# Triangle attention in a four-stage kernel: scores computed twice on 32-row tiles, maxima and subtraction from PSUM, heads turned by 64-column transposes

## The reference, cut to what the change touches

The numbers here are `H = W = 56`, 8 heads of `dk = 8`; the softmax runs over j.

## Time and profile before

| | |
|---|---|
| time, median of 3 (lowest to highest) | 922.32 us (921.81 to 925.36) |
| the profiled execution, its own time | 926.47 us |
| its span, slowest core (all cores) | 924.6 us (910.8 to 924.6) |
| PE busy | 731.8 us (79%) |
| DVE busy | 588.9 us (64%) |
| ACT busy | 342.1 us (37%) |
| stretch 266.0 to 283.0 us: granted PE clock | 0.81 |
| stretch 296.0 to 326.3 us: PE, DVE busy, clock | 30.30, 16.51 us, 1.00 |
| stretch 350.5 to 382.6 us: PE, DVE busy, clock | 23.60, 32.01 us, 0.95 |
| stretch 382.6 to 424.0 us: PE, DVE busy, clock | 25.56, 41.37 us, 0.84 |
| stretch 424.0 to 466.0 us: PE, DVE busy, clock | 27.13, 41.97 us, 0.80 |

### The profile page before, as it was taken

One profiled execution on the slowest core, in us unless ns is written; L12 is line 12 of the kernel. 1 busy time (PEld: TensorE's weight loads), 2 busy tenths in 40 slices (PEclk: granted clock), 3 DMA queues, 4 the chain that ended last, 5 costly groups with the idle time before them and its releaser, 6 DMA issues. The chain is left out here.

```text
span 924.6 us, 19101 instructions; the slowest of 8 cores (910.8 to 924.6 us)
## 1 busy us (share of the span) xinstructions
PE 731.8 (79%) x8287; PEld 389.3 (42%) x8287; DVE 588.9 (64%) x845; ACT 342.1 (37%) x724; POOL 73.6 (8%) x53
## 2 busy tenths in 40 slices
PE   8999999999988987557685485778885778884377
PEld 3532333233346975455564253323333423333355
DVE  2546656666426558999988556586576486567524
ACT  2214444444445375435230243416612415621112
POOL 4000000000010100000020000013004013002200
PEclk7759999999989999977787786999998899997559
DMA  3200000000000000000000000000000000000001
GB/s 61 60 12 1 1 1 1 1 1 2 1 0 1 2 1 4 2 4 3 3 4 4 1 0 1 1 0 1 1 1 1 0 0 1 1 1 0 2 1 37
DMA packets 14726, 5.05 MB, mean 5 GB/s; under 512 B 13043, under 2 KB 14643, under 8 KB 14643
## 3 DMA queue, kind: packets, MB, share of 16 engines
q1 hardware_dynamic: 13757, 3.67, 1.8%
q10 hardware_dynamic: 886, 0.16, 0.1%
HBM read 3.02 MB, written 0.80 MB: 4 GB/s over the span
## 5 line engine op out<-in xcount | busy, mean ns | idle before, releaser
L358 DVE TENSOR_REDUCE nl_part<-nl_banks 112x1 f32<-112x448 f32 x196 | 112.5, 618 | 93.5 <-PE nl_banks L202 93.3
L329 ACT ACTIVATE nl_probs<-nl_banks 128x448 f32<-128x448 f32 (+1 forms) x175 | 85.9, 541 | 122.9 <-PE nl_banks L243 122.9
L620 PE MATMUL tri_banks<-tri_area,tri_values 128*16 128x56 f32 (+1 forms) x3584 | 66.6, 238 | 53.4 <-DVE tri_area L794 53.3
L202 PE MATMUL nl_banks<-nl_phi,nl_theta 32*112 32x448 f32 x392 | 104.7, 629 | 0.0
L234 PE MATMUL nl_banks<-nl_theta,nl_phi 32*128 32x448 f32 (+1 forms) x350 | 98.4, 615 | 0.0
L794 DVE TENSOR_TENSOR tri_area<-tri_area,tri_v2s 128x1792 f32<-128x1792 f32 x42 | 82.2, 2020 | 18.4 <-ACT tri_area L735 18.4
L257 PE MATMUL nl_banks<-nl_probs,nl_g 128*33 128x448 f32 (+1 forms) x350 | 89.1, 570 | 0.0
L620 PEld LDWEIGHTS tri_banks<-tri_area,tri_values 128*16 128x16 f32 (+1 forms) x3584 | 56.3, 106 | 65.0 <-DVE tri_area L794 45.0
L1124 PE MATMUL gat_banks<-gat_gather,nodes 128*64 128x98 f32 (+1 forms) x448 | 46.2, 357 | 28.3 <-POOL nodes L1330 14.3
L234 PEld LDWEIGHTS nl_banks<-nl_theta,nl_phi 32*128 32x128 f32 (+1 forms) x350 | 28.3, 189 | 56.2 <-ACT nl_probs L329 47.3
L1124 PEld LDWEIGHTS gat_banks<-gat_gather,nodes 128*64 128x64 f32 x448 | 28.8, 162 | 53.5 <-issue 26.5
(11 more groups left out here) (226 smaller groups left out, 1187.1 us busy)
## 6 DMA issues: line engine op xcount, KB each, us to landing
out_dram<-fft_Y SPq DMA_DIRECT2D x8, 98.0 KB
gat_wvp<-in_graph_wvp_dram SPq DMA_DIRECT2D x2, 192.0 KB
nl_x_in<-in_x_dram SPq DMA_DIRECT2D x1, 320.0 KB
nl_x_in<-in_x_dram SPq DMA_DIRECT2D x1, 304.0 KB
nl_x_in<-in_x_dram SPq DMA_DIRECT2D x2, 128.0 KB, 3.7
gat_wqk<-in_graph_wqk_dram SPq DMA_DIRECT2D x1, 256.0 KB
fft_tab<-in_dft_dram SPq DMA_DIRECT2D x1, 146.0 KB, 2.2
tri_wo<-in_L_conv_Wo_dram SPq DMA_DIRECT2D x8, 8.0 KB
```

The lines of the kernel that those rows point to most:

```text
L202: mm = pe.matmul(bank[0:TT, 0:NQ], projected[THETA][r:r + D, q:q + TT], projected[PHI][r:r + D, kc * NQ:(kc + 1) * NQ], start=True, stop=True)
L329: act.activation(probs[0:KT[m], i % 4, :], ps[0:KT[m], S_BANKS[i % 3], 0:NQ], ACT.Exp).then_inc(probs_ready, 1)
L358: dve.tensor_reduce(part[:, t, kc:kc + 1], ps[0:TT, BANK[n], 0:NQ], AX.X, ALU.max).then_inc(dve_out, 1)
L620: mm = pe.matmul(ps[32 * g:32 * g + m, 2 + 2 * (p % 2) + ii // 7, (ii % 7) * W:(ii % 7 + 1) * W], v1s[s][:, GR * ii + g, q, :], wv_[:, buf ...
```

```diff
+    DH = DK // 2
+    PITCH = 2 * DK
+    TL = 4
+    NTL = W // TL
+    T_PER = NTL // NU
+    V_BANKS, S_BANKS = (0, 1, 6, 7), (2, 3, 4, 5)
+    FIRST_T_BANKS = (0, 1, 4, 5)
+    GROUPS = H // 4
...
-        S = sb("S", [P, HH + 1, JP, W])
-        mx = sb("mx", [P, 2, W])
-        TURNED, WV = JP * W, UI * 4 * W
-        area = sb("area", [P, max(2 * TURNED + 3 * WV, HH * N)])
-        ET = area[:, 0:2 * TURNED].rearrange("p (s j l) -> p s j l", s=2, l=W)
-        V1S = 3 * H * 4 * DK
-        values = sb("values", [P, max(V1S + H * C, 2 * JP * W)])
-        v1s_ = values[:, 0:V1S]
-        v1p = values[:, V1S:V1S + H * C].rearrange("p (i c) -> p i c", c=C)
-        v2s = sb("v2s", [P, HEADS, 4, W])
+        xT = third[:, :]
+        S = sb("S", [P, HH, JP, W])
+        mx = sb("mx", [P, 2, 2, HW])
...
+        TURNED, WV = N, UI * DH * W
+        area = sb("area", [P, max(2 * TURNED + WB * WV, HH * N)])
+
+        E = area[:, 0:2 * TURNED].rearrange("p (b i l) -> p b i l", b=2, l=W)
...
+        def turned_by(p, tl):
+            return "dve" if p == 0 and tl % 2 else "act"
...
+        def t_bank(p, tl):
+            return FIRST_T_BANKS[tl % 4] if p == 0 else tl % 2
...
+                    w, r = (wk, 0) if what == "K" else (wq, C)
+                    mm = pe.matmul(pt[:, 0:CH], w[r:r + C, :], xT[r:r + C, c * CH:(c + 1) * CH], start=True, stop=True)
...
+            def score_tiles(t):
+
+                for step in range(2):
+                    for b in range(2):
+                        for s in range(2):
+                            j, r = 4 * t + 2 * b + step, 32 * (2 * b + s)
+                            mm = pe.matmul(ps[64 * s:64 * s + JP, s_bank(t, b), step * HW:(step + 1) * HW].rearrange("p (h l) -> p h l", l=W),
+                                           shifted(qT[r:r + 32, :], j, [[W, JP]]), km[r:r + 32, :, j * W:(j + 1) * W], start=True, stop=True)
+                return mm
...
-            for j in range(H):
-                n = j // 2
-                if j % 2 == 0 and n >= len(S_BANKS):
-                    e, count = s_emptied(n - len(S_BANKS))
-                    pe.wait_ge(s_by[e], count)
-                at = (j % 2) * HH * W
-                mm = pe.matmul(ps[:, S_BANKS[n % len(S_BANKS)], at:at + HH * W].rearrange("p (h l) -> p h l", l=W),
-                               shifted(qT[:, 0, :], j, [[W, 2 * JP]]), km[:, :, j * W:(j + 1) * W], start=True, stop=True)
-                if j % 2:
-                    mm.then_inc(s_mm, 1)
-            for n in range(PREP_AT["V1", 0], len(PREP)):
-                prepare(n)
-
-            def transposes(p, tjs):
-
-                pe.wait_ge(exp_done, p + 1)
-                for tj in tjs:
-                    if tj >= 2:
-                        pe.wait_ge(t_out, p * (H // 4) + tj - 1)
-                    elif p:
-                        pe.wait_ge(t_out, p * (H // 4))
-                    for m in range(4):
-                        mm = pe.transpose(ps[:, tj % 2, m * P:(m + 1) * P], shifted(S[:, slot(p), 0, :], 4 * tj + m, [[W, 2 * JP]]), ident[:, :])
+                pe.wait_ge(prep_by[e], max(prepared(n)[1] for n in range(FIRST_V) if prepared(n)[0] == e))
+            for t in range(GROUPS):
+                if t >= 2:
+                    pe.wait_ge(max_out, t - 1)
+                score_tiles(t).then_inc(max_mm, 1)
+                if ("max", t) in BESIDE:
+                    prepare(PREP_AT["V", BESIDE["max", t]])
+            for t in range(GROUPS):
+                if t < 2:
+                    pe.wait_ge(max_out, GROUPS - 1 + t)
+                else:
+                    pe.wait_ge(less_ready, t - 1)
+                score_tiles(t).then_inc(s_mm, 1)
+                if ("exp", t) in BESIDE:
+                    prepare(PREP_AT["V", BESIDE["exp", t]])
...
+            def transposes(p, tls):
+
+                if p == 0:
+                    pe.wait_ge(exp_done, GROUPS)
+                ring = len(FIRST_T_BANKS) if p == 0 else 2
+                for tl in tls:
+                    if tl >= ring:
+                        e = turned_by(p, tl - ring)
+                        pe.wait_ge(t_by[e], taken_turns(p, tl - ring, e))
+                    for m in range(TL):
+                        mm = pe.transpose(ps[0:JP, t_bank(p, tl), m * P:(m + 1) * P], shifted(S[:, slot(p), 0, :], TL * tl + m, [[W, JP]]), ident[:, :])
...
                 for hf in range(2):
-                    for s in (1, 0):
-                        for g in range(GR):
-                            src = shifted(turned(p, s)[:, 0, :], (hf * (IIS // 2) * GR + g) * W, [[GR * W, IIS // 2], [1, W]])
-                            mm = pe.matmul(ps[32 * g:32 * g + 32, 6 + hf, 0:HC], ones[:, s, :], src, start=(s == 1), stop=(s == 0))
+                    for g in range(GR):
+                        mm = pe.matmul(ps[32 * g:32 * g + 32, 6 + hf, 0:HC], ones[:, :], shifted(E[:, p % 2, 0, :], (hf * (IIS // 2) * GR + g) * W, [[GR * W, IIS // 2], [1, W]]), start=True, stop=True)
...
+                if what == "T" and e == "dve":
+                    engine.wait_ge(prep_act, prepared(n)[1])
+                    engine.tensor_copy(xT[C:2 * C, cols], xT[0:C, cols]).then_inc(x_twice, 1)
...
+        def turns_out(engine, e, p, tl):
+
+            engine.wait_ge(t_mm, p * NTL + tl + 1)
+            for s in range(2):
+                ins = plain_copy(engine, e, E[64 * s:64 * s + 64, p % 2, :, TL * tl:TL * tl + TL], ps[0:JP, t_bank(p, tl), :].rearrange("p (l s n) -> p s n l", l=TL, s=2)[:, s, 0:H, :])
+            ins.then_inc(t_by[e], 1)
...
-            def exponentials(p):
-                act.wait_ge(sub_done, p + 1)
-
-                act.activation(S[:, slot(p) + 1, 0:H, :], S[:, slot(p), 0:H, :], ACT.Exp)
-                act.activation(S[:, slot(p), 0:H, :], S[:, slot(p), 0:H, :], ACT.Exp).then_inc(exp_done, 1)
-
-            exponentials(0)
...
+            for t in range(GROUPS):
+                act.wait_ge(less_ready, t + 1)
+                act.activation(S[:, :, 4 * t:4 * t + 4, :], S[:, :, 4 * t:4 * t + 4, :], ACT.Exp).then_inc(exp_done, 1)
...
+                act.wait_ge(sum_mm, p + 1)
+                act.activation(guess[p], ps[:, 6:8, 0:HC], ACT.Ln).then_inc(log_done, 1)
+                act.wait_ge(log_done, p + 1)
+                act.activation(guess[p], guess[p], ACT.Exp, scale=-1.0).then_inc(guessed, 1)
...
-            def maxima(p):
-                dve.tensor_reduce(mx[:, p % 2, :], S[:, slot(p), 0:H, :].rearrange("q j l -> q l j"), AX.X, ALU.max).then_inc(mx_done, 1)
-
-            def less_maxima(p):
-                dve.wait_ge(mx_done, p + 1)
-                dve.tensor_tensor(S[:, slot(p), 0:H, :], S[:, slot(p), 0:H, :], mx[:, p % 2, :].unsqueeze(1).broadcast_to([P, H, W]), ALU.subtract).then_inc(sub_done, 1)
-
-            def head_sums(p):
-                dve.wait_ge(sum_mm, p + 1)
-                dve.reciprocal(rsum[p].rearrange("p (f n) -> p f n", f=2), ps[:, 6:8, 0:HC]).then_inc(rsum_done, 1)
+            def maxima():
+
+                for t in range(GROUPS):
+                    dve.wait_ge(max_mm, t + 1)
+                    if t == 0:
+                        dve.tensor_copy(mx[:, :, :, :], group(t)).then_inc(max_out, 1)
+                        continue
+                    dve.wait_ge(max_out, t)
+                    dve.tensor_tensor(mx[:, :, :, :], group(t), mx[:, :, :, :], ALU.max).then_inc(max_out, 1)
+                dve.wait_ge(max_out, GROUPS)
+                dve.tensor_tensor(mx[:, 0, :, :], mx[:, 0, :, :], mx[:, 1, :, :], ALU.max).then_inc(max_step, 1)
+                dve.wait_ge(max_step, 1)
+                dve.tensor_tensor(mx[:, 0, 0, :], mx[:, 0, 0, :], mx[:, 0, 1, :], ALU.max).then_inc(max_step, 1)
+
+            def less_maxima():
+
+                dve.wait_ge(max_step, 2)
+                for t in range(GROUPS):
+                    dve.wait_ge(s_mm, t + 1)
+                    to = S[:, :, 4 * t:4 * t + 4, :].rearrange("p h (b j) l -> p b j h l", b=2)
+                    most = mx[:, 0, 0, :].rearrange("p (h l) -> p h l", h=HH).unsqueeze(1).unsqueeze(1).broadcast_to([P, 2, 2, HH, W])
+                    dve.tensor_tensor(to, group(t).rearrange("p b j (h l) -> p b j h l", h=HH), most, ALU.subtract).then_inc(less_ready, 1)
+
+            def reciprocals(p):
+
+                dve.wait_ge(guessed, p + 1)
+                dve.tensor_tensor(rsum[p], ps[:, 6:8, 0:HC], guess[p], ALU.mult).then_inc(newton, 1)
+                dve.wait_ge(newton, p + 1)
+                dve.scalar_tensor_tensor(rsum[p], rsum[p], 2.0, guess[p], ALU.subtract, ALU.mult).then_inc(rsum_done, 1)
...
-            scores_out(dve, "dve")
-            for e in ("act", "dve"):
-                dve.wait_ge(s_by[e], S_BY.count(e))
-            dve.wait_ge(pads_cleared, PADS)
-            maxima(0)
-            less_maxima(0)
+            maxima()
+            less_maxima()
+            for tl in range(NTL):
...
-                if p + 1 < HH:
```

(154 more changed lines are left out.)

101 lines of the change are left out of this document (42 added, 59 removed).

## The result

The changed kernel takes 893.03 us (median of 4 executions, 891.41 to 896.5); the kernel before took 922.32 us in the same comparison (median of 3, 921.81 to 925.36). Executions in a slower state, in which the cores of one die show a lower granted clock than the others, are left out of every time and ratio here; the kernel before had one at 947.57 us. The ratio is 0.9679, 95% interval 0.9632 to 0.9725: faster by 3.2%. The forecast was 880 us with a range up to 893, so the direction was right and the gain was overestimated; the measured time lies at the very end of the range, 0.03 us beyond it.

The account below looks back on a forecast made before the run. The prediction took PE, then DVE, to set the pace ahead of the loop, and DVE in it. Its terms, -19 + 1 - 19 - 12.5 + 7.5 = -42 us, gave 880 us, range 866 to 893.

Parts of the forecast that it names:

- The loop term: Loop over the four head pairs: maxima and subtraction -19, reciprocals -12.5, returning waits +7.5 us.
- The first two terms: In the loop: 9.5 us of maxima and subtraction go twice, -19; four 5.05 us reciprocals become two operations each, -12.5.
- The wait term: In the loop: DVE's 3.67 us wait for the last turned tile appears at two more pair boundaries, +7.5 us.
- The step that failed: Ahead of the loop, first score to first product: 43 us instead of 62.3, a gain of 19 us.
- the fear of 0.25 us for each record: Score passes: small matmuls don't overlap across row groups, 448 records take 111 us instead of 32, whole about 959 us.
- PE keeps up with DVE: Score passes: PE makes a group's sixteen records of 224 columns in about 1.02 us, against 1.15 us per DVE operation.
- the forecast of 8 us for the turning on two engines: Ahead of the loop, after the score passes: turning shared by two engines takes 8 us.
- The preparation: Before the first score: the doubled x, less the second query copy, costs about 1 us more.

## Why the direction was right and the gain too large

**The main cause of the measured gain.** The kernel became faster by 3.2% because the loop over head pairs was bound by DVE and lost DVE work: four reciprocals of 5.05 us became two operations of 0.97 and 0.98 us, and two rounds of reduction and subtraction (9.5 us each) left the loop. The loop fell from 156.3 to 126.6 us. With the reciprocal put back alone it took 142.2 us, with reduction and subtraction of the old sizes put back as well 156.2 us, and the kernel then ran at 0.9952 of the time before. PE's changes in the loop (transposes with 64 columns of weights, half the matmuls for the sums) gave no shorter loop once DVE's work was back; what they are worth with that work gone, no run shows. The smaller part of the gain, 7.2 us, came from the stretch ahead of the loop.

**The loop term: right mechanism, too small.** The forecast was -19 for maxima and subtraction, -12.5 for the reciprocals and +7.5 for waits that would show at two more boundaries between pairs, in all -24; measured were -29.7. The first two terms stand: the reciprocal put back lengthened DVE's own part by 12.3 us. The wait term was mis-sized: it took the one wait that was visible before (3.67 us) as the price of every boundary. On the average of the cores the waits for the last turned tile grew from 3.6 us at one boundary to 5.0 us at three, so by 1.4 us and not by 7.5; on the slowest core the three are 1.20, 2.68 and 1.95 us.

The 3.67 us were no fixed price. With PE at full clock behind the middle of the pair the wait is 1.20 us, as at 12 of the 24 boundaries (eight cores, three each) of the changed kernel. In the kernel before, DVE's reciprocal stood in the middle of the pair; PE stood 4.75 us behind it and then ran slowly:

```profile
457.92 1.68 PE L620 MATMUL tri_banks<-tri_area,tri_values 128*8 128x56 f32 x64 [4.75 <-DVE tri_area L794]
459.54 1.97 PE L584 MATMUL tri_banks<-ident,tri_S 128*128 128x128 f32 x8
```

The granted clock was 0.55 from 457.9 to 464.3 us and 1.00 behind it, where a unit took 0.97 us and eight transposes 1.16. By the starts of the rows this spell made PE 2.4 us late. On another core of the same execution it was 0.9 us shorter, and so was the wait (2.73 us). That a unit and eight transposes repeat in 1.93 us now and in 1.99 before comes to only 0.4 us over seven units. With the reciprocal alone put back into the changed kernel, the three waits came to 8.6 us on average instead of 5.0. So taking the reciprocals out removed part of the waits as well, which the forecast priced at nothing.

**The step that failed: first score to first product, forecast 43 us instead of 62.3, measured 55.1.** The terms were two passes of 14 operations at 1.15 us (16 each), 1 for folding the maxima, 1 for the last exponential and 8 for the turning; they add up to 42 and not 43, which changes nothing here. They were partly right. A pair of banks costs DVE 1.09 us and the pitch is 1.13 to 1.18 us, as estimated (1.15), and PE makes the sixteen records of a group in 1.04 us, so the small matmuls do overlap; the fear of 0.25 us for each record did not come true. The Trainium skill, "TensorEngine Tiling (Array Packing)", section Key Properties, says that different tiles can load weights and multiply in parallel; this trace agrees: a record of 224 columns takes 65 ns on 32-row tiles (1.04 us / 16), against 247 ns in the kernel before, which used all 128 rows (27.68 us / 112).

Two things were missing:

1. The value jobs. The change puts four of them between the groups, and the sum gave them no time. The forecast checked that PE keeps up with DVE and stopped there: with 1.04 us of 1.13 to 1.18 PE keeps up, but has no slack. PE rows of the changed kernel, a value job and the two groups behind it:

```profile
289.49 2.10 PE L580 MATMUL tri_banks<-tri_wide,nodes 64*64 64x64 f32 x32
291.52 1.80 PE L589 MATMUL tri_banks<-tri_area,tri_v1s 32*64 32x224 f32 x32
```

Each job holds PE 2.1 us and DVE then waits 1.78 to 1.92 us. With seven eighths of these matmuls left out the stretch fell by 6.6 us, from 55.2 to 48.6 us.

2. The clearing of the v1 buffer, which made the turning 11.9 us long instead of 8. The queries lie in the same memory, so GpSimd can clear it only when the last score matmul is done, and ACT waited for that ahead of the turning although only its copies of v1, after the turning, need it. The memset on GpSimd and ACT's first turned copies:

```profile
324.42 6.08 POOL L835 MEMSET tri_v1s<- 128x7176 f32 x1 [58.35 <-PE tri_banks L589]
```
```profile
330.54 2.19 ACT L714 ACTIVATE tri_area<-tri_banks 64x224 f32<-64x224 f32 x6 [4.06 <-POOL tri_v1s L835]
```

In the kernel before the same wait cost nothing, since its memset ran beside DVE's first reduction (316.71 to 322.88):

```profile
316.08 4.59 POOL L805 MEMSET tri_values<- 128x5376 f32 x1 [43.75 <-PE tri_banks L568]
```

In the changed kernel it ends at 330.50 and ACT starts at 330.54, 4.06 us idle, while PE's ring of four banks stands full. The wait (`act.wait_ge(v1s_cleared, 1)`) stands in the same place in both kernels; the forecast of 8 us for the turning on two engines did not take it into account. With that wait moved behind the turning, the turning took 7.25 us instead of 11.9 and the stretch 50.6 us; with both edits the stretch took 45.2 us on average and 44.5 on four cores, close to the 43 of the forecast. That shows these two as the cause of the miss here.

**The preparation** cost 0.2 us more, where 1 was forecast.

**What stays open.** The triangle stage accounts for -36.7 us, 5.3 us short of the forecast -42, and the timed medians for only -29.3 (922.32 to 893.03 us). Between the two profiled executions the time fell by 35.1 us. That of the kernel before (926.47) lay 4.2 us above its median and that of the changed one (891.41) 1.6 below, which is 5.8 of the 7.4 us between the two figures. Why one execution of a kernel takes some us more than another (921.81 to 925.36 and 891.41 to 896.5 us) was not traced. The graph and Fourier stages, whose code is untouched, took 358.1 us before and 359.3 after on the average of the cores (span less the start of the graph stage). So the miss of 13 us against 880 is 5.3 us in the stage, where 11.8 us of the forecast gain ahead of the loop did not come, the loop gave 5.7 us more than forecast and the preparation cost 0.8 us less, and the rest is mostly such differences between executions. By the stage alone the time would have been about 886, inside the range. And the loop's gain beyond the forecast hid half of the error ahead of it, which was luck.

## What to carry to other kernels

When a loop is bound by one engine, add up what leaves that engine, but price the waits at the boundaries from a boundary where the other engines run as they will run afterwards: the work that leaves can be what slowed them. When small jobs are placed between the steps of a pipeline, ask how much slack the engine that makes them has in one step (here 0.1 us against a job of 2.1 us); nearly all that exceeded it was paid here (waits of 1.8 to 1.9 us a job). And read every wait ahead of a phase for what it protects: one that stands a phase too early can cost most of the operation it waits for (here 4.6 us of a memset of 6.08).

## What the hardware showed that was not expected

The cost of a small matmul did not follow its moving columns. Groups of matmuls and weight loads of the kernel before and then of the changed one (busy us, mean ns of one, idle before):

```profile
L584 PE MATMUL tri_banks<-ident,tri_S 128*128 128x128 f32 x224 | 35.6, 306 | 2.5 <-ACT tri_area L735 1.3 <-ACT tri_v2s L725 1.2
```

```profile
L625 PE MATMUL tri_banks<-ident,tri_S 128*64 128x128 f32 x224 | 31.8, 293 | 5.0 <-ACT tri_area L714 2.8 <-ACT tri_S L761 2.3
L580 PE MATMUL tri_banks<-tri_wide,nodes 64*64 64x64 f32 x224 | 14.7, 257 | 0.0
L580 PEld LDWEIGHTS tri_banks<-tri_wide,nodes 64*64 64x64 f32 x224 | 13.8, 171 | 3.1 <-issue 2.4 <-DVE tri_area L711 0.7
```

A value job moves only 64 columns per record, yet takes 66 ns a record (14.7 us / 224), as much as a 32-row score record with 224 columns (65 ns). Its weight loads are busy for 13.8 of its 14.7 us, so it looks as if loading 64 columns of weights, new for every matmul, sets the pace here; no run isolated it. The transposes kept their 128 moving columns and halved their weights from 128 to 64 columns, and eight of them at full clock fell from 1.16 to 1.09 us.

And a spell at a low granted clock lengthens the wait at the boundary between two head pairs. On the slowest core of the changed kernel the clock fell shortly before the second boundary; two windows there (clock in front of the DMA share):

```profile
389.00:393.40 4.40, 4.28 (x137) 3.48 (x138) 4.40 (x4) 1.40 (x4) 0.00 (x0) 0.65 0.02 4
394.40:400.30 5.90, 5.90 (x222) 5.01 (x223) 4.34 (x3) 4.32 (x13) 0.00 (x0) 1.00 0.03 7
```

In the first window, 0.65 of full speed, one unit took 1.70 us and its eight transposes 1.76, in the second, at 1.00 (2.4 GHz), 0.98 and 1.09 us. The wait at this boundary was 2.68 us; the first boundary, with PE at full clock over the last seven units, had 1.20. The loop no longer contains DVE work that hides such a spell. Not every wait beyond 1.20 us comes from the clock: ahead of the third boundary (1.95 us) it was at full speed, and one unit took 0.76 us too long, 0.49 of them in a pause for which the profile shows no releaser.
